# Zero matmuls in the first phase of a four-stage transformer kernel, and its last loads and stores issued from two queues

## The chip, the cores and the metric

The program runs on one core of one Trainium2 chip. The metric is the device time of one execution in microseconds. The core has a matrix engine (TensorE, PE in the profile, PEld for its weight loads), VectorE (DVE), ScalarE (ACT), GpSimd (POOL), and SyncE (SP), which here only issues DMAs. Every engine works through its own instruction list in order and waits on semaphores for the others. DMAs can be issued by SP, ACT and POOL; before the change ACT issues none.

## The reference, cut to what matters

```python
# x: (4, 256, 128) float32, ctx: (4, 512, 128), two gates each for attention and feed-forward
x = x + tanh(g_xattn[0]) * attention_0(layernorm(x), ctx, ctx)     # softmax(scale * q k^T) v
x = x + tanh(g_ffn[0])   * quantised_ffn(layernorm(x))              # int8-like rounding
x = x + tanh(g_xattn[1]) * attention_1(layernorm(x), ctx)           # similarity attention, both ways
x = x + tanh(g_ffn[1])   * mixture_of_experts(layernorm(x))         # 8 experts, top 2, capacity 320
return x
```

The first line is the phase in which TensorE's zeros are put. The last line ends in a sum per token: the residual, the even experts' rows, the odd experts' rows, and the last expert's. The change touches how the pieces of this sum travel.

## The kernel before, in words

The 1,024 tokens are 8 tiles of 128 rows (`NT = 8`), two tiles for each of the 4 batch entries (`TPB = 2`, `NB = 4`). All engines are programmed by hand: the order of the code of an engine is the order in which it runs, and each step waits on named semaphores.

**The head.** SP loads 16 scale rows, two tiles of `x`, the identity, the keys of batch entry 0, and then the rest. POOL fills constants, among them `zero`, a 128x128 tile of zeros that is later stored to HBM (the third increment of `fills_ready`). DVE and ACT normalise. TensorE (`block.tensor`) then does, in this order: a 16-column transpose of the scale rows (L865), `turn_rows_a(0)` (two transposes of normalised tiles), `turn_keys(0)` (four transposes of scaled keys, copied out by ACT in `take_ksT`, L631), `scores_a(0)` and `scores_a(1)` (128x512 matmuls, L883), `turn_rows_a(1)`, `turn_probs("a", 0)`, `turn_keys(1)`, `values_a(0)` and so on. All helpers that transpose have line L854. DVE takes the row maximum of the scores (L1374), then normalises tiles 2 and 3 (L1347), which `turn_rows_a(1)` needs. ACT takes the exponential (L640). A 128x128 float32 matmul leaves two rows in the trace, a transpose one, a score matmul two. `keep_clock`, used in later stages, is a helper of the same kind as the new `zeros`: it multiplies the identity with constants into a bank that nobody reads.

**The tail.** The sums of the experts lie in HBM in `both_rows`, an even half (`even_tok`, residual and even experts) and an odd half. When the last scatter-add of the even half has landed (`added[0]`), SP loads the even half back in four pieces of two tiles, in the order 2, 3, 0, 1 (L422, `back`, shown by the profile as `x<-both_rows`). The semaphore `back_in[1]` covers pieces 2 and 3 together, `back_in[0]` pieces 0 and 1. POOL adds the odd half to each piece in the same order 2, 3, 0, 1 (L597, one increment of `total_pool` each); for pieces 0 and 1 the odd half already holds the last expert's part, which DVE has put there. DVE adds the last expert's part to pieces 0 and 1 first (L1768 and L1769), and then to pieces 2 and 3, each after POOL's add (`total_ready`). SP stores the four pieces in the order 0, 2, 1, 3 (L429), each when its last add is done, and waits for all the stores.

```python
for j in (*range(FINAL_POOL, NB), *range(FINAL_POOL)):   # SP before: loads 2, 3, 0, 1
for j in (0, 2, 1, 3):                                   # SP before: stores
    if j < FINAL_POOL:                                   # FINAL_POOL = 2
        sp.wait_ge(total_pool, NB - FINAL_POOL + j + 1)
    else:
        sp.wait_ge(total_ready, j - FINAL_POOL + 1)
```

Of the kernel before, what the change touches and what calls it, by code (L numbers as in the profile page):

```python
# [25 lines left out]
P = 128  # L26
NB = 4
NT = 8
TPB = NT // NB
# [7 lines left out]
NE = 8  # L37
# [36 lines left out]
def build(nc, x, ctx_keys, ctx_T, small, w_gate, w_up, w_down, w_qv, w12_T, w3_T, c32_in, c16_in, out):  # L74
    x_tok = x.rearrange("b (h p) d -> p (b h) d", p=P)
    out_rows = out.rearrange("b s d -> (b s) d")
    out_tok = out_rows.rearrange("(i p) d -> p i d", p=P)
# [4 lines left out]
    even_tok, odd_tok = (both_rows[n * TOK:(n + 1) * TOK, :].rearrange("(i p) d -> p i d", p=P) for n in range(2))  # L82

    with ExitStack() as stack:
        def sb(name, shape, dt=F32):
            return stack.enter_context(nc.sbuf_tensor(name, shape, dt))

        def sem(name):
            return stack.enter_context(nc.semaphore(name))

        bank = [stack.enter_context(nc.psum_tensor(f"bank{n}", [P, HALF], F32)) for n in range(8)]
# [130 lines left out]
        back, sum7, odd = x2, tq, tqc  # L222
        zero = sb("zero", [P, P])
# [51 lines left out]
        fills_ready, sigexp_done, gates_ready = sem("fills_ready"), sem("sigexp_done"), sem("gates_ready")  # L275
# [29 lines left out]
        out_stored, rows_out = sem("out_stored"), sem("rows_out")  # L305
# [8 lines left out]
        added = [sem("added_even"), sem("added_odd")]  # L314
        odd_back = sem("odd_back")
        yT_psum, yT_ready, added_short = sem("yT_psum"), sem("yT_ready"), sem("added_short")
        total_ready = sem("total_ready")
        last_odd_ready, total_pool = sem("last_odd_ready"), sem("total_pool")
        back_in = [sem(f"back_in{j}") for j in range(NB // 2)]
# [23 lines left out]
        FINAL_POOL = 2  # L343
# [21 lines left out]
        def wsl(k):  # L365

            return slice(k * P, (k + 1) * P) if k < 6 else slice(6 * P, 6 * P + FI)


        @block.sync  # L370
        def _(sp):
            sp.dma_start(xs[:, :], scale_rows).then_inc(rows_in, 16)

            sp.dma_start(x0[:, 0:TPB, :], x_tok[:, 0:TPB, :]).then_inc(x_in, 16)
            sp.dma_start(c32[:, 0:P], c32_in[:, 0:P]).then_inc(ident_in, 16)
            keys_tok = ctx_keys.rearrange("b (j p) d -> p (b j) d", p=P)
            sp.dma_start(keys[:, 0:NJ, :], keys_tok[:, 0:NJ, :]).then_inc(keys_in, 16)
            sp.dma_start(x0[:, TPB:NT, :], x_tok[:, TPB:NT, :]).then_inc(x_rest_in, 16)
            sp.dma_start(keys[:, NJ:NB * NJ, :], keys_tok[:, NJ:NB * NJ, :]).then_inc(keys_rest_in, 16)
            sp.dma_start(sm[:, :], small).then_inc(small_in, 16)  # L380
            sp.dma_start(c32[:, P:N_C32], c32_in[:, P:N_C32]).then_inc(c32_in_s, 16)
            for n, w in enumerate((w_gate, w_up)):
                for c, (r, m) in enumerate(FC):
                    sp.dma_start(wf[0:m, wsl(3 * n + c)], w[r:r + m, :]).then_inc(wf_in, 16)
            sp.dma_start(wf[:, wsl(6)], w_down).then_inc(wf_in, 16)
            sp.dma_start(c16[:, :], c16_in).then_inc(c16_in_s, 16)
            sp.dma_start(keysT[:, :, :], ctx_T).then_inc(keysT_in, 16)
            sp.dma_start(wqv[:, :, :], w_qv.rearrange("(k p) n -> p k n", p=P)).then_inc(wqv_in, 16)
            def load_w12(e):
                if e >= WR:  # L390
                    n = e - WR
                    sp.wait_ge(wl_pool, n + 1) if n < 2 else sp.wait_ge(wl_ready, NF * (n - 1))
                sp.dma_start(w12[:, e % WR, :], w12_T[:, e, :]).then_inc(w12_in[e % WR], 16)

            for e in range(NE):
                if e < WR:
                    load_w12(e)
                sp.dma_start(w3[:, e, :, :], w3_T[:, e, :, :]).then_inc(w3_in, 16)
            sp.wait_ge(fills_ready, 3)
            for i in range(NT):  # L400
                sp.dma_start(odd_tok[:, i, :], zero[:, :]).then_inc(out_stored, 16)
            load_w12(WR)
            load_w12(WR + 1)
            for b in range(NB):
                tiles = slice(b * TPB, (b + 1) * TPB)

                sp.wait_ge(x3_ready, b + 1)
                sp.dma_start(even_tok[:, tiles, :], x3[:, tiles, :]).then_inc(out_stored, 16)

                sp.wait_ge(z_pool["n"], (b + 1) * TPB) if b < POOL_N else sp.wait_ge(z_ready["n"], (b - POOL_N + 1) * TPB)  # L410
                sp.dma_start(z_tok[:, tiles, :], z["n"][:, tiles, :]).then_inc(rows_out, 16)
            for e in range(WR + 2, NE):
                load_w12(e)
            sp.wait_ge(out_stored, 16 * (NB + NT))
            sp.wait_ge(rows_out, 16 * NB)
            sp.wait_ge(added[1], 16 * 2 * (NE // 2 - 1))
            sp.wait_ge(added_short, 16 * (NE // 2 - 1))
            sp.dma_start(odd[:, :, :], odd_tok).then_inc(odd_back, 16)
            sp.wait_ge(added[0], 16 * 2 * (NE // 2))
            for j in (*range(FINAL_POOL, NB), *range(FINAL_POOL)):  # L420
                tiles = slice(j * TPB, (j + 1) * TPB)
                sp.dma_start(back[:, tiles, :], even_tok[:, tiles, :]).then_inc(back_in[j // 2], 16)  # L422
            for j in (0, 2, 1, 3):
                tiles = slice(j * TPB, (j + 1) * TPB)
                if j < FINAL_POOL:
                    sp.wait_ge(total_pool, NB - FINAL_POOL + j + 1)
                else:
                    sp.wait_ge(total_ready, j - FINAL_POOL + 1)
                sp.dma_start(out_tok[:, tiles, :], back[:, tiles, :]).then_inc(out_stored, 16)  # L429
            sp.wait_ge(out_stored, 16 * (2 * NB + NT))  # L430

# [173 lines left out]
        def _(act):  # L605
# [237 lines left out]
            for n, c in enumerate(LAST_ORDER):  # L843
# [2 lines left out]
                act.activation(yhl[rows, c, 0, :], last_out(c)[rows, :], ACT.Copy, scale=ws[rows, c, NE - 1:NE])\  # L846
                    .then_inc(xh_ready, 1)


        @block.tensor  # L850
        def _(pe):
            def transposes(dst, src, n, dt_ident=ident):
                for k in range(n):
                    ins = pe.transpose(dst(k), src(k), dt_ident)  # L854
                return ins

            def keep_clock(n, to):

                for _ in range(n):
                    pe.matmul(bank[to][:, 0:2 * P], ident, c32[:, K_ID:K_ID + 2 * P], start=True, stop=True)  # L860

            pe.wait_ge(ident_in, 16)

            pe.wait_ge(z_ready["rows"], 1)
            pe.transpose(bank[4][:, 0:NB * NJ], zs[:, :], ident[0:NB * NJ, 0:NB * NJ]).then_inc(scolT_ready, 1)  # L865

            def turn_rows_a(b):
                pe.wait_ge(z_ready["a"], (b + 1) * TPB)
                if b:
                    pe.wait_ge(zT_ready["a"], b)  # L870
                transposes(lambda t: ROWS_A[:, t * P:(t + 1) * P],
                           lambda t: z["a"][:, b * TPB + t, :], TPB).then_inc(zT_psum["a"], 1)

            def turn_keys(b):
                pe.wait_ge(ksT_ready, b) if b else pe.wait_ge(ks0_ready, NJ // 2)
                pe.wait_ge(ks_ready, b * NJ + NJ // 2)
                transposes(lambda j: KEYS_A[:, j * P:(j + 1) * P], lambda j: ks[:, b * NJ + j, :], NJ)\
                    .then_inc(ksT_psum, 1)

            def scores(k, i, left, right):  # L880
                if i >= 2:
                    pe.wait_ge(exp_ready[k], i - 1)
                pe.matmul(bank[i % 2][:, :], left[:, i, :], right[:, i // TPB, :], start=True, stop=True)\  # L883
                    .then_inc(scores_ready, 1)

            def turn_probs(k, i):
                pe.wait_ge(exp_ready[k], i + 1)
                if i >= 2:
                    pe.wait_ge(pT_ready[k], i - 1)
                transposes(lambda j: bank[2 + i % 2][:, j * P:(j + 1) * P],  # L890
                           lambda j: probs[:, i % 2, j * P:(j + 1) * P], NJ).then_inc(pT_psum[k], 1)

            def scores_a(i):
                if i % TPB == 0:
                    pe.wait_ge(zT_ready["a"], i // TPB + 1)
                    pe.wait_ge(ksT_ready, i // TPB + 1)
                scores("a", i, zT["a"], ksT)
# [12 lines left out]

            turn_rows_a(0)
            turn_keys(0)
            scores_a(0)
            scores_a(1)
            turn_rows_a(1)
            turn_probs("a", 0)
            turn_keys(1)
# [129 lines left out]
            for i in range(NT + 4):  # L1047
# [33 lines left out]
                if i < NT and t == 1:  # L1081

                    pe.wait_ge(pw_ready, b + 1)
                    for n in range(b * TPB, (b + 1) * TPB):
                        pe.matmul(SMALL[:, S_H + b:S_H + b + 1], z["c"][:, n, :], pw[:, n:n + 1],
                                  start=(n % TPB == 0), stop=(n % TPB == TPB - 1))
# [8 lines left out]
                    for j in range(NJ):  # L1095
                        ins = pe.matmul(bank[4][:, 0:TPB * P], keys[:, b * NJ + j, :],  # L1096
                                        probsT[:, b % 2, j, :, :].rearrange("p t m -> p (t m)"),
                                        start=(j == 0), stop=(j == NJ - 1))
# [20 lines left out]
            for s in range(1, NT):  # L1119
                ins = pe.matmul(bank[0][:, s * NE:NT * NE], ones16, m16[:, 0:(NT - s) * NE], start=False,  # L1120
                                stop=(s == NT - 1))
# [765 lines left out]
```

## Time and profile before

| what | value |
|---|---|
| median of 3 runs | 187.48 us (186.34 to 188.14) |
| profiled execution, its own time | 186.05 us |
| its span, first to last instruction | 184.3 us |
| mean granted TensorE clock | 0.954 |
| PE busy | 153.1 us (83%) |
| DVE busy | 133.1 us (72%) |
| ACT busy | 88.9 us (48%) |
| POOL busy | 84.6 us (46%) |

The span leaves out 1.75 us of the execution's own time. The busy shares are averages over four stages with different limits, so they don't tell what ends the head or the tail; for that the chain of waits and the timeline of those stretches are read. A busy time of PE is modelled at its end, so paces are read from the starts of successive rows, or from a merged row that covers several.

### The profile page before, as it was taken

The numbers are of one execution on the slowest core, as the hardware profiler recorded it, in microseconds if no ns is written. First come the engines' busy times: TensorE is split into PE (matmuls) and PEld (weight loads), VectorE is DVE, ScalarE is ACT, GpSimd is POOL, SyncE is SP. The second block draws the span as 40 slices with busy tenths as digits, with TensorE's granted clock in tenths as the row PEclk, the third lists the DMA queues.
The fourth block names the chain that finished last, engine by engine and source line by source line (L and its number), as shares of the span: only waits on it lengthen the run. The fifth ranks groups of instructions, "written<-read, shape, count | busy, mean of one in ns | idle before, by whom it ended". The sixth has DMA issues, their size and how long they took to land.

```text
span 184.3 us, 2971 instructions
## 1 busy us (share of the span) xinstructions
PE 153.1 (83%) x899; PEld 121.5 (66%) x899; DVE 133.1 (72%) x477; ACT 88.9 (48%) x229; POOL 84.6 (46%) x110
## 2 busy tenths in 40 slices
PE   0589699746459888989999888999999999999970
PEld 0336486622156655867888767799898797898860
DVE  3756876577978998828667999958488786664362
ACT  4334566365723225653662532334566776685210
POOL 2180672604924310101334324058858888867423
PEclk9999999995756999999999999999999999999996
DMA  4999990000330000000012210003343662233844
GB/s 106 301 311 359 359 311 9 2 0 0 114 114 0 7 0 0 0 0 7 25 57 59 60 28 0 0 20 55 41 133 36 158 150 25 22 28 32 141 114 114
DMA packets 17086, 15.19 MB, mean 82 GB/s; under 512 B 1868, under 2 KB 14688, under 8 KB 16944
## 3 DMA queue, kind: packets, MB, share of 16 engines
q1 hardware_dynamic: 14208, 13.31, 23.5%
q0 software_dynamic: 2864, 1.71, 7.9%
q8 instruction: 7, 0.11, 0.2%
q14 instruction: 7, 0.06, 0.1%
HBM read 12.03 MB, written 3.21 MB: 83 GB/s over the span
## 4 chain that ended last, share of the span: by engine, by line
PE 52%; DVE 25%; issue 7%; DMA 5%; ACT 5%; POOL 3%; POOLq 0%; SPq 0%; DVEq 0%; ACTq 0%
PE bank L883 6%; PE bank L1238 6%; PE bank L854 5%; PE bank L1202 4%; PE bank L1208 4%; PE bank L1203 4%; PE bank L907 3%; PE bank L1096 3%; POOL both_rows L580 3%; PE bank L860 3%; PE bank L1153 3%; DMA both_rows<-x,idx_s 2%; DVE h L1469 2%; DVE oh L1694 2%; PE bank L1215 2%
## 5 line engine op out<-in xcount | busy, mean ns | idle before, releaser
L580 POOL DMA_INDIRECT both_rows<-x,idx_s x14 | 22.4, 1599 | 4.7 <-issue 4.0
L1816 DVE TENSOR_TENSOR room<-bank,probsT 128x320 f32<-128x320 f32 x32 | 15.5, 489 | 12.1 <-ACT probsT L822 11.9
L1202 PE MATMUL bank<-xhl,whl 128*128 128x320 f32 x64 | 22.0, 352 | 1.0 <-ACT xhl L777 0.7
L822 ACT ACTIVATE probsT<-bank 128x320 f32<-128x320 f32 x32 | 13.9, 438 | 17.2 <-PE bank L1208 17.2
L1203 PE MATMUL bank<-xhl,whl 128*128 128x320 f32 x64 | 19.2, 308 | 0.0
L860 PE MATMUL bank<-c 128*128 128x256 f32 x56 | 15.9, 434 | 0.0
L559 POOL DMA_INDIRECT keys<-z_rows,idx_g x11 | 11.3, 1024 | 9.8 <-DVE ws L1728 6.8
L1208 PE MATMUL bank<-xhl,whl 128*128 128x320 f32 x64 | 14.5, 311 | 0.0
L1202 PEld LDWEIGHTS bank<-xhl,whl 128*128 128x128 f32 x64 | 12.0, 188 | 2.7 <-ACT xhl L777 1.0
L860 PEld LDWEIGHTS bank<-c 128*128 128x128 f32 x56 | 11.5, 216 | 1.6
L1203 PEld LDWEIGHTS bank<-xhl,whl 128*128 128x128 f32 x64 | 12.1, 188 | 0.4
L883 PE MATMUL bank<-room,zT_a 128*128 128x512 f32 x16 | 10.0, 728 | 2.3 <-issue 1.4
L1238 PE MATMUL bank<-room,w 128*128 128x320 f32 x40 | 11.7, 434 | 0.0
L907 PEld LDWEIGHTS bank<-keys,probsT 128*128 128x128 f32 x64 | 7.9, 191 | 4.5 <-ACT probsT L648 4.0
L1208 PEld LDWEIGHTS bank<-xhl,whl 128*128 128x128 f32 x64 | 10.6, 188 | 0.3 <-DVE xhl L1782 0.3
L907 PE MATMUL bank<-keys,probsT 128*128 128x128 f32 x64 | 9.0, 283 | 1.9 <-ACT probsT L648 1.9
L640 ACT ACTIVATE probs<-bank,nmax_a 128x512 f32<-128x512 f32 x8 | 5.5, 687 | 10.3 <-DVE nmax_a L1374 10.3
L854 PE MATMUL bank<-c,probs 128*128 128x128 f32 x64 | 10.0, 280 | 0.3 <-ACT probs L640 0.3
L648 ACT ACTIVATE probsT<-bank 128x512 f32<-128x512 f32 x16 | 9.5, 592 | 1.1 <-PE bank L854 1.0
L1374 DVE TENSOR_REDUCE nmax_a<-bank 128x1 f32<-128x512 f32 x8 | 5.5, 689 | 5.8 <-PE bank L883 5.8
L1799 DVE TENSOR_TENSOR whl<-w,whl 128x256 fp32r<-128x256 f32 x24 | 9.0, 417 | 0.0
L1238 PEld LDWEIGHTS bank<-room,w 128*128 128x128 f32 x40 | 7.2, 189 | 2.6 <-DVE room L1816 0.6
(287 smaller groups left out, 393.5 us busy)
## 6 DMA issues: line engine op xcount, KB each, us to landing
w<-w_T SPq DMA_DIRECT2D x8, 512.0 KB, 3.6
w<-w_T SPq DMA_DIRECT2D x8, 256.0 KB, 8.3
keysT<-ctx_T SPq DMA_DIRECT2D x1, 1024.0 KB, 7.2
keys<-ctx_keys SPq DMA_DIRECT2D x1, 768.0 KB, 6.8
both_rows<-zero SPq DMA_DIRECT2D x8, 64.0 KB, 6.3
both_rows<-x_wt SPq DMA_DIRECT2D x4, 128.0 KB, 1.8
z_rows<-z_a SPq DMA_DIRECT2D x4, 128.0 KB, 2.0
tqc<-both_rows SPq DMA_DIRECT2D x1, 512.0 KB, 4.6
```

The costliest lines, as they stand in the source:

```text
L559: pool.indirect_dma_start(rows, None, z_rows, bass.IndirectOffsetOnAxis(ap=idx, axis=0))\
L580: pool.indirect_dma_start(both_rows, bass.IndirectOffsetOnAxis(ap=idx, axis=0), rows, None, bounds_check=2 * TOK - 1, oob_is_err=False, co ...
L822: act.activation(silu[:, n % 2, :], bank[2 * (n % 2)][:, 0:CAP], ACT.Silu).then_inc(silu_e, 1)
L854: ins = pe.transpose(dst(k), src(k), dt_ident)
L860: pe.matmul(bank[to][:, 0:2 * P], ident, c32[:, K_ID:K_ID + 2 * P], start=True, stop=True)
L883: pe.matmul(bank[i % 2][:, :], left[:, i, :], right[:, i // TPB, :], start=True, stop=True)\
L907: ins = pe.matmul(bank[4 + n % 2][:, 0:P], probsT[:, b % 2, j, t, :], keys[:, b * NJ + j, :], start=(j == 0), stop=(j == NJ - 1))
L1202: pe.matmul(dst, whl[:, e % 2, 0, cols], xhl[:, e % 2, 0, :], start=True, stop=False)
L1203: pe.matmul(dst, whl[:, e % 2, 1, cols], xhl[:, e % 2, 0, :], start=False, stop=False)
L1208: ins = pe.matmul(dst, whl[:, e % 2, 0, cols], xhl[:, e % 2, 1, :], start=False, stop=True)
L1238: ins = pe.matmul(YT[:, :], w3[:, e, c, :], he[:, e % 2, c, :], start=(c == 0), stop=(c == NF - 1))
L1816: dve.tensor_tensor(he[:, e % 2, c, :], bank[2 * (n % 2) + 1][:, 0:CAP], silu[:, n % 2, :], ALU.mult)\
```

## The change

TensorE gets 14 matmuls of the tile `zero` with itself, 128x128 float32, into `bank[5]`, whose first use by the program comes later on the same engine: 6 as soon as `zero` is filled, 2 behind the transpose of the scale rows, 2 behind `turn_keys(0)` and 4 behind `scores_a(1)`. In the tail SP keeps the loads of pieces 2 and 0 and the stores of pieces 0 and 1; ACT, behind its last activation, issues the loads of pieces 3 and 1 and the stores of pieces 2 and 3. SP and ACT wait for the same semaphores as SP did before.

```diff
--- before.py
+++ after.py
@@ -417,15 +417,12 @@
             sp.wait_ge(added_short, 16 * (NE // 2 - 1))
             sp.dma_start(odd[:, :, :], odd_tok).then_inc(odd_back, 16)
             sp.wait_ge(added[0], 16 * 2 * (NE // 2))
-            for j in (*range(FINAL_POOL, NB), *range(FINAL_POOL)):
+            for j in (2, 0):
                 tiles = slice(j * TPB, (j + 1) * TPB)
                 sp.dma_start(back[:, tiles, :], even_tok[:, tiles, :]).then_inc(back_in[j // 2], 16)
-            for j in (0, 2, 1, 3):
+            for j in range(FINAL_POOL):
                 tiles = slice(j * TPB, (j + 1) * TPB)
-                if j < FINAL_POOL:
-                    sp.wait_ge(total_pool, NB - FINAL_POOL + j + 1)
-                else:
-                    sp.wait_ge(total_ready, j - FINAL_POOL + 1)
+                sp.wait_ge(total_pool, NB - FINAL_POOL + j + 1)
                 sp.dma_start(out_tok[:, tiles, :], back[:, tiles, :]).then_inc(out_stored, 16)
             sp.wait_ge(out_stored, 16 * (2 * NB + NT))
 
@@ -846,6 +843,14 @@
                 act.activation(yhl[rows, c, 0, :], last_out(c)[rows, :], ACT.Copy, scale=ws[rows, c, NE - 1:NE])\
                     .then_inc(xh_ready, 1)
 
+            act.wait_ge(added[0], 16 * 2 * (NE // 2))
+            for j in (3, 1):
+                tiles = slice(j * TPB, (j + 1) * TPB)
+                act.dma_start(back[:, tiles, :], even_tok[:, tiles, :]).then_inc(back_in[j // 2], 16)
+            for j in range(FINAL_POOL, NB):
+                tiles = slice(j * TPB, (j + 1) * TPB)
+                act.wait_ge(total_ready, j - FINAL_POOL + 1)
+                act.dma_start(out_tok[:, tiles, :], back[:, tiles, :]).then_inc(out_stored, 16)
 
         @block.tensor
         def _(pe):
@@ -859,10 +864,18 @@
                 for _ in range(n):
                     pe.matmul(bank[to][:, 0:2 * P], ident, c32[:, K_ID:K_ID + 2 * P], start=True, stop=True)
 
+            def zeros(n):
+
+                for _ in range(n):
+                    pe.matmul(bank[5][:, 0:P], zero[:, :], zero[:, :], start=True, stop=True)
+
+            pe.wait_ge(fills_ready, 3)
+            zeros(6)
             pe.wait_ge(ident_in, 16)
 
             pe.wait_ge(z_ready["rows"], 1)
             pe.transpose(bank[4][:, 0:NB * NJ], zs[:, :], ident[0:NB * NJ, 0:NB * NJ]).then_inc(scolT_ready, 1)
+            zeros(2)
 
             def turn_rows_a(b):
                 pe.wait_ge(z_ready["a"], (b + 1) * TPB)
@@ -910,8 +923,10 @@
 
             turn_rows_a(0)
             turn_keys(0)
+            zeros(2)
             scores_a(0)
             scores_a(1)
+            zeros(4)
             turn_rows_a(1)
             turn_probs("a", 0)
             turn_keys(1)
```

Two places are shown in the order of instructions. The first is the start of TensorE's list. Names: `c` is the constants with the identity, `zs` the 16 scale rows, `z_a` normalised rows, `room` the scaled keys and their transposes, `zT_a` turned rows. Before:

```order
L865 MATMUL bank<-c,zs 128x16
L854 MATMUL bank<-c,z_a 128x128 x2
L854 MATMUL bank<-c,room 128x128 x4
L883 MATMUL bank<-room,zT_a 128x512 x2
L854 MATMUL bank<-c,z_a 128x128 x2
L854 MATMUL bank<-c,probs 128x128 x4
```

And TensorE's list in the changed kernel, whose line numbers are higher (L870 is the new helper):

```order
L870 MATMUL bank<-zero 128x128 x6
L877 MATMUL bank<-c,zs 128x16
L870 MATMUL bank<-zero 128x128 x2
L859 MATMUL bank<-c,z_a 128x128 x2
L859 MATMUL bank<-c,room 128x128 x4
L870 MATMUL bank<-zero 128x128 x2
L896 MATMUL bank<-room,zT_a 128x512 x2
L870 MATMUL bank<-zero 128x128 x4
L859 MATMUL bank<-c,z_a 128x128 x2
L859 MATMUL bank<-c,probs 128x128 x4
```

Nothing of the program's own work has changed its place; the four groups of zeros stand between the pieces.

The second place is the end of SP's list, with the semaphores that each DMA waits for. Before:

```order
L418 DMA tqc<-both_rows 128x8x128 [waits added_odd,added_short,rows_out,out_stored]
L422 DMA x<-both_rows 128x2x128 [waits added_even]
L422 DMA x<-both_rows 128x2x128 x3
L429 DMA out<-x 128x2x128 [waits total_pool]
L429 DMA out<-x 128x2x128 [waits total_ready]
L429 DMA out<-x 128x2x128 [waits total_pool]
L429 DMA out<-x 128x2x128 [waits total_ready]
```

In the changed kernel the end of SP's list, and behind it the end of ACT's:

```order
L422 DMA x<-both_rows 128x2x128 [waits added_even]
L422 DMA x<-both_rows 128x2x128
L426 DMA out<-x 128x2x128 [waits total_pool] x2
L843 ACTIVATE zhl<-bank,ws 128x128 [waits y_psum] x2
L849 DMA x<-both_rows 128x2x128 [waits added_even]
L849 DMA x<-both_rows 128x2x128
L853 DMA out<-x 128x2x128 [waits total_ready] x2
```

Two loads and the two stores that wait for DVE have moved from SP to the end of ACT's list.

## Rows read from the trace of the kernel before

**Rows 1.** Span and mean granted clock of the core.
```profile
core 0: 184.3 us, clock 0.954
```

**Rows 2.** Chain that ended last, the head (start us, us, what).
```profile
6.07 0.69 PE bank L854 x2
6.84 1.10 PE bank L854 x4
...
8.71 2.06 PE bank L883 x2
10.79 0.69 DVE nmax_a L1374
...
12.23 0.72 DVE z_a L1347 x2
...
22.11 1.10 PE bank L883 x2
```

**Rows 3.** Timeline of PE, merged (start us, us, what, [idle before <- releaser]).
```profile
4.98 0.26 PE L865 MATMUL bank<-c,zs 16*128 16x16 f32 x1 [4.98 <-DVE zs L1356]
...
8.71 3.75 PE L883 MATMUL bank<-room,zT_a 128*128 128x512 f32 x4 [0.78 <-ACT room L631]
13.01 0.69 PE L854 MATMUL bank<-c,z_a 128*128 128x128 f32 x2 [0.55 <-DVE z_a L1347]
...
14.08 0.60 PE L854 MATMUL bank<-c,room 128*128 128x128 f32 x4
...
23.05 1.05 PE L907 MATMUL bank<-keys,probsT 128*128 128x128 f32 x8
23.94 0.60 PE L854 MATMUL bank<-c,probs 128*128 128x128 f32 x4
...
43.16 0.58 PE L966 MATMUL bank<-room,wguT 128*128 128x512 f16 x1 [2.48 <-DVE room L1458]
...
52.62 0.79 PE L950 MATMUL bank<-c,am_h 128*128 128x128 f32 x2 [4.27 <-DVE am_h L1443]
```

**Rows 4.** Windows, PE alone (from:to, us, busy (records), granted clock, DMA share, GB/s).
```profile
10.00:14.00 4.00, 3.45 (x9) 1.00 0.99 314
...
47.00:47.50 0.50, 0.50 (x2) 0.50 0.00 0
48.00:48.50 0.50, 0.34 (x2) 1.00 1.13 123
...
57.00:57.50 0.50, 0.50 (x3) 0.50 0.00 0
58.50:59.00 0.50, 0.38 (x7) 1.00 0.00 0
```

**Rows 5.** Timeline of POOL in the head.
```profile
1.21 0.20 POOL L448 MEMSET zero<- 128x128 f32 x1
...
10.08 4.18 POOL L459 TENSOR_SCALAR room<-keys,scol 128x128 f32<-128x128 f32 x12 [3.38 <-DMA keys<-ctx_keys]
```

**Rows 6.** Timeline of the tail, all engines.
```profile
174.80 1.01 ACT L846 ACTIVATE zhl<-bank,ws 64x128 fp32r<-64x128 f32 x3 [2.23 <-PE bank L1215]
...
175.48 1.91 SPq L422 DMA_DIRECT2D x<-both_rows  x4
...
178.32 2.77 POOL L597 TENSOR_TENSOR x<-x,tqc 128x256 f32<-128x256 f32 x4 [5.51 <-DMA x<-both_rows]
...
180.33 0.42 DVE L1769 TENSOR_TENSOR x<-bank,tq 128x256 f32<-128x256 f32 x1
180.44 1.96 SPq L429 DMA_DIRECT2D out<-x  x4
```

**Rows 7.** Chain that ended last, one piece of the tail.
```profile
175.90 2.29 DMA x<-both_rows
```

**Rows 8.** DMA issues: KB each, median us from issue to landing.
```profile
out<-x SPq DMA_DIRECT2D x4, 128.0 KB, 2.0
```

**Rows 9.** Costliest groups, POOL's indirect DMAs (busy us, mean ns).
```profile
L580 POOL DMA_INDIRECT both_rows<-x,idx_s x14 | 22.4, 1599 | 4.7 <-issue 4.0
```

## The prediction

> **What bounds the kernel now.** I read the spans first: 184.3 us from first to last instruction [rows 1], in an execution of 186.05 us, so 1.75 us lie around the span. That execution is 1.43 us faster than the median of the runs shown (187.48), which themselves spread over 1.8 us; I make the sum against the profiled execution and take the difference off the median.
>
> No one engine is the bound, so I read the chain of waits. In the head it goes through TensorE: two transposes at 6.07, four at 6.84, the first score matmul from 8.71 to 10.77, then DVE's row maximum at 10.79 and on to the normalising at 12.23 [rows 2]. The same shapes later are twice as fast: a score matmul takes 2.06 us at 8.71 and 1.10 us at 22.11 [rows 2], and four transposes take 1.10 us at 6.84 [rows 2] and 0.60 at 23.94 [rows 3]. So TensorE works at the lower of its levels, 1.2 GHz, in the head, although the granted clock is printed as 1.00 there [rows 4]; the pace of the rows decides. At 14.08 four transposes already take 0.60 [rows 3], the full pace.
>
> The timeline of the tail shows the other place. SP issues four loads in 1.91 us from 175.48; POOL cannot begin until 178.32, adds four pieces without a gap until 181.09, and SP issues four stores in 1.96 us from 180.44 [rows 6]. A store lands 2.0 us after its issue [rows 8]. The last issue begins at about 180.44 + 3/4 x 1.96 = 181.91 and lands at 183.9, just ahead of the end of the span. DVE's last piece was ready at 180.75 [rows 6], so it waited 1.16 us for its turn on SP.
>
> **The tail, step by step.** Loads: pieces 2 and 3 are both wanted before POOL's first add. The second load began at 175.90 and landed 2.29 us later [rows 7]. ACT's last activation ends at 175.81 [rows 6]; its first load is issued somewhere between 175.5 (if the DMA is not held up behind that activation) and 175.85. At the same time to land, POOL starts 0.05 to 0.4 us earlier. Pieces 0 and 1 follow 0.5 us later at most and are needed only after two adds of 0.7 us, so they stay hidden; without that cover each tenth of lateness would cost a tenth.
>
> POOL is then done at 180.7 to 181.05 instead of 181.09. SP stores piece 1 at once, not behind a third store: it lands at 182.7 to 183.05. DVE's piece 3 is ready at 180.75 as before, since DVE's eight additions follow one another and not POOL; ACT stores it at 180.77, and it lands at 182.8. So the end moves from 183.9 to between 182.8 and 183.05: a gain of 0.85 to 1.1 us, and I take 0.95. Nothing is queued behind ACT's new waits: they are the last of its list. The price of an issue on ACT stands in no row. From below it costs nothing more than on SP (0.49 each, 1.96 / 4 [rows 6]); from above I take POOL's indirect DMA, 1.60 us [rows 9]. ACT's are the same direct DMAs as SP's, so I take 0.49, and keep 1.60 for a rival.
>
> The Trainium skill (DMA: Bandwidth & Descriptors, Issuing engines are not separate DMA queues) says that issuing from several engines saves only the time on the sequencer. By that rule nothing but issue time is gained here, two places in the row of stores, about 1 us; the rows above give the same bound in another way, and no run here shows yet whether two queues land as fast as one.
>
> **The head, step by step.** The 14 zeros are 28 rows of the 128x128 kind. Eight such rows take 1.05 us at full pace [rows 3], so 0.13 a row, 0.26 a matmul at most; at half pace I take 0.22 a row, from the spacing of the first transposes (0.69 and 1.10 us for two and four, the last one's drain of about 0.45 included), so 0.44 a matmul. Where they stand:
> - Six wait only for the tile of zeros, filled at 1.41 [rows 5]: 1.5 to 4.2 us. The next piece starts at 4.98 [rows 3]. Hidden.
> - Two from about 5.1 to 5.95; the next transposes start at 6.07. Hidden, or 0.1 late.
> - Two behind the keys' transposes, 0.5 to 0.9 us, in an idle stretch of 0.78 us while ACT copies [rows 3]. Hidden, or 0.1 late.
> - Four behind the second score matmul, 0.9 us at full pace, 1.75 at half. The matmuls end at 8.71 + 3.75 = 12.46, and the next transposes wait for DVE until 13.01 [rows 3]. At full pace the second score ends sooner and they are hidden; at half pace they run to 14.0 or later and cost about 1.0.
>
> What they give depends on when the pace doubles. If it does before 6.8, the chain saves 0.50 on the keys' transposes and 0.96 on the first score, 1.46 in all; the faster transposes at 6.07 are hidden, since the keys come no sooner. Behind that the chain is DVE, ACT and PE passing work, which moves as a whole. The nearest thing that cannot move is POOL's scaling of the later keys: it starts at 10.08, held by a load, 0.35 us a tile [rows 5], so the second batch entry's four are done at 11.5, and their transposes, 14.08 now [rows 3], would come at 12.6 even with the whole 1.46. If the pace doubles at T between 8.71 and 10.77, only the rest of the first score is halved: about (10.5 - T) / 2, from 0.9 down to 0.
>
> When is T? In this trace the pace doubled three times. TensorE began to work without a break at 8.71, 43.16 and 52.62 [rows 3]; the pace was full by 14.08 in the first case, and the granted clock changed between 47.0 and 48.5 in the second and 57.0 and 59.0 in the third [rows 4], about 4 to 6 us behind each start. In the changed kernel TensorE works from 1.5 to 4.2, pauses 0.8 us and goes on from about 5.1 almost without a break. Counted from 5.1, T is 9 to 11; counted from 1.5, it is 5.5 to 7.5. In the trace of before a pause of 0.77 us, ahead of 8.71, did not leave the count running from 6.07, or the pace would have doubled before 12.5. So the later one is likelier; I take T = 9.6 and 0.45 us.
>
> The Trainium skill (TensorE: Matmul & The Clock Gate, What's actually happening) says that the slow clock is the default and activity releases it; the halved paces above agree, by 2.06 against 1.10 us. The same page says that the penalty of this ramp is under 1% of a typical kernel; by it the whole of the change to the head would be under 1.9 us, and my upper bound from rows is 1.46.
>
> **The sum.** 0.95 + 0.45 = 1.4 us less: 186.05 - 1.4 = 184.65 on the scale of the profiled execution, 187.48 - 1.4 = **186.1** on that of the median.
>
> **The rivals.**
> - The early clock: the pause of 0.8 us doesn't count, and T is before 6.8. Then 1.46 + 0.95 = 2.4 less, 185.1. For it speaks that TensorE is busy in most of the time from 1.5 on; against it the pause of similar length in the trace of before. Chance 0.32.
> - The zeros don't raise the clock sooner, because multiplying zeros doesn't count or the pauses reset it. Then the last four run at half pace in front of `turn_rows_a(1)`: 1.0 lost, 0.95 won, 187.5. No row shows a matmul of zeros; the later stage's idle multiplications are of the identity with constants. Chance 0.10.
> - The tail's second queue brings only half or less, because the four pieces share the same transfers and land later together: 0.45 in the head and about 0.2 in the tail, 186.8. Against it: all four loads were in flight together before, too. Chance 0.11.
> - Slower: an issue on ACT costs as much as POOL's, 1.60 us. Pieces 3 and 1 then land 1.2 and 1.6 us later, POOL and behind it DVE's last two pieces wait for them, and ACT's second store begins at about 182.7 and lands at 185.9: 2.0 lost in the tail, 0.45 won in the head, 189.0. It decides from about 0.8 us an issue on, where the tail's gain is gone. Chance 0.05.
>
> **How the numbers follow.** The forecast case has 0.42 and its own spread, 185.4 to 186.8, from T (0.9 to 0) and the tail (0.85 to 1.1). A median of three runs of this kernel lies some 0.5 us to either side, since single runs spread by 1.8. 8 times in 10 the time is then between 184.5 and 187.5: the early clock is inside but for its lowest tail, the useless zeros in half, the dear ACT issue outside. About 1% (1.9 us) is what a measurement of this kernel can tell from no change. Faster by more means below 185.6: most of the early clock and the lowest part of the forecast, 0.37. Slower by more means above 189.35: part of the last rival, 0.04. The rest is 0.59.
>
> **What would show it.** The first score matmul's two rows: 2.06 us long if nothing changed, 1.1 if the clock was early, in between if T is near 9.6; and the starts of the DVE rows behind them. The first transposes of the second turn at 13.01 should come sooner by the same; if they wait for the zeros, TensorE's idle time in front of them is gone and they come later. In the tail POOL's first add should follow 0.05 to 0.4 us sooner behind the last scatter, SP's and ACT's stores overlap, and the last issue come 1 us sooner after POOL's end. I would be wrong on the whole if the stages between gave the shift back: if the work from 14 to 175 us got longer by as much as the head got shorter.

## The result, and the profile after

| | before | changed |
|---|---|---|
| median | 186.46 us (17 runs, 185.75 to 189.03) | 185.39 us (17 runs, 184.64 to 185.79) |
| span of the profiled execution | 184.3 us | 183.1 us |

The ratio is 0.993 with a 95% interval of 0.9911 to 0.995: faster, by less than 1%. The median of before over 17 runs is 1.0 us lower than that of the three runs the prediction started from. Some executions of the kernel before take one to two per cent longer (2 of these 17 took 189.0 us); the ratios, here and below, leave such executions out, the medians don't, and none of the changed kernel's 41 on three occasions is above 186.15 us.

The span, and then TensorE's timeline of the head in the changed kernel (start us, us, what; L870 is `zeros`, L859 the transposes, L896 the scores):

```profile
core 0: 183.1 us, clock 0.955
```
```profile
1.47 2.93 PE L870 MATMUL bank<-zero 128*128 128x128 f32 x12 [1.47 <-POOL zero L445]
5.03 0.26 PE L877 MATMUL bank<-c,zs 16*128 16x16 f32 x1 [0.64 <-DVE zs L1371]
5.22 1.22 PE L870 MATMUL bank<-zero 128*128 128x128 f32 x4
6.23 0.63 PE L859 MATMUL bank<-c,z_a 128*128 128x128 f32 x2
6.90 1.09 PE L859 MATMUL bank<-c,room 128*128 128x128 f32 x4
7.78 1.06 PE L870 MATMUL bank<-zero 128*128 128x128 f32 x4
8.76 2.33 PE L896 MATMUL bank<-room,zT_a 128*128 128x512 f32 x4
10.93 1.05 PE L870 MATMUL bank<-zero 128*128 128x128 f32 x8
12.51 0.44 PE L859 MATMUL bank<-c,z_a 128*128 128x128 f32 x2 [0.53 <-DVE z_a L1362]
...
21.58 1.10 PE L896 MATMUL bank<-room,zT_a 128*128 128x512 f32 x2 [1.39 <-issue]
```

The keys' transposes still take 1.09 us at 6.90, half pace, as in [rows 2]. The two scores together take 2.33 us where they took 3.75 [rows 3]: the pace doubled inside the first of them. The kept trace has the moments at which the granted clock changed; the first of them is the rise in the head, at 9.53 us here and at 13.79 before. The last four zeros run at full pace (8 rows in 1.05 us) and end before the second turn, which still waits 0.53 us for DVE. The fifth score comes at 21.58 where it came at 22.11 [rows 2], 0.53 us earlier, and that shift reaches the tail: DVE's additions there begin 0.56 us earlier. POOL's last scatter-add and DVE's first addition, before and then changed:

```profile
171.26 1.55 POOL L580 DMA_INDIRECT both_rows<-x,idx_s  x1 [0.30 <-issue]
177.47 0.42 DVE L1768 TENSOR_TENSOR tq<-bank,tqc 128x256 f32<-128x256 f32 x1 [1.27 <-PE bank L1279]
```
```profile
170.70 1.55 POOL L577 DMA_INDIRECT both_rows<-x,idx_s  x1 [0.30 <-issue]
176.91 0.42 DVE L1783 TENSOR_TENSOR tq<-bank,tqc 128x256 f32<-128x256 f32 x1 [1.27 <-PE bank L1294]
```

The tail, all engines (ACTq and SPq are the DMA issues of the two queues), with the two groups of stores and of loads as the DMA view lists them (KB each, median us from issue to landing):

```profile
174.24 0.76 ACT L843 ACTIVATE zhl<-bank,ws 64x128 fp32r<-64x128 f32 x2 [2.23 <-PE bank L1230]
174.37 0.89 SPq L422 DMA_DIRECT2D x<-both_rows  x2
...
174.69 0.45 ACTq L849 DMA_DIRECT2D x<-both_rows  x1
174.90 0.36 ACT L843 ACTIVATE zhl<-bank,ws 128x128 fp32r<-128x128 f32 x1
...
177.41 2.78 POOL L594 TENSOR_TENSOR x<-x,tqc 128x256 f32<-128x256 f32 x4 [5.16 <-DMA x<-both_rows]
...
179.41 1.26 ACTq L853 DMA_DIRECT2D out<-x  x2
179.53 1.06 SPq L426 DMA_DIRECT2D out<-x  x2
```
```profile
x<-both_rows SPq DMA_DIRECT2D x2, 128.0 KB, 2.5
x<-both_rows ACTq DMA_DIRECT2D x2, 128.0 KB, 2.8
out<-x ACTq DMA_DIRECT2D x2, 128.0 KB, 2.2
out<-x SPq DMA_DIRECT2D x2, 128.0 KB, 2.4
```

POOL's first add comes 3.04 us behind SP's first load (2.84 in [rows 6]), and the span ends 5.69 us behind that add (184.3 - 178.32 = 5.98 before). So the loads got 0.20 slower and the stores 0.29 faster: 0.09 us together. The rest of the shift lies ahead of the moved DMAs: POOL's last scatter-add, from its start to SP's first load behind it, took 3.67 us here and 4.22 before. Nothing in the change aims at it; whether the change has a part in it isn't shown. Of the 1.2 us of span, 0.56 are the head's, 0.55 that scatter's, 0.09 the tail's.

### The profile page after: what moved, and what is told of

Same layout as the page of the kernel before. It is cut to its first block, busy times and chain, and to the rows that moved or that the text cites. A ratio compares the mean times of both kernels' runs of the same rounds, so it can differ in the third digit from the quotient of the medians.

```text
span 183.1 us, 3027 instructions
## 1 busy us (share of the span) xinstructions
PE 156.5 (85%) x927; PEld 126.2 (69%) x927; DVE 133.2 (73%) x477; ACT 88.8 (48%) x229; POOL 84.6 (46%) x110
## 3 DMA queue, kind: packets, MB, share of 16 engines
q1 hardware_dynamic: 13120, 12.79, 22.5%
## 4 chain that ended last, share of the span: by engine, by line
PE 59%; DVE 25%; issue 5%; ACT 5%; DMA 3%; POOLq 1%; POOL 1%; SPq 0%; DVEq 0%; ACTq 0%
PE bank L1253 6%; PE bank L896 6%; PE bank L1217 5%; PE bank L1223 5%; PE bank L859 4%; PE bank L1218 4%; PE bank L920 3%; PE bank L1111 3%; PE bank L1230 3%; PE bank L1168 3%; PE bank L865 3%; DVE h L1484 2%; PE bank L1245 2%; DVE oh L1709 2%; DVE nmax_a L1389 1%
## 5 line engine op out<-in xcount | busy, mean ns | idle before, releaser
L859 PE MATMUL bank<-c,probs 128*128 128x128 f32 x64 | 9.9, 277 | 0.3 <-ACT probs L637 0.3
L896 PE MATMUL bank<-room,zT_a 128*128 128x512 f32 x16 | 8.6, 630 | 1.5 <-issue 1.4
```

## The experiments

The theory after the result: the head gives what the prediction priced, by when the clock rises; the tail gives much less than 0.95 us. The rivals: nearly all of it from the head, or from the tail's loads. Each half was put alone into the kernel before, and then each half of the tail.

**The zeros alone.**

```diff
+            pe.wait_ge(fills_ready, 3)
+            zeros(6)
...
+            zeros(2)   # behind the scale rows, and 2 behind turn_keys(0)
...
+            zeros(4)   # behind scores_a(1); the tail is that of before
```

> The kernel before with the 14 zero matmuls alone, loads and stores of the tail as before. Theory A (head and tail each give their part): 0.5 us less than before (ratio 0.997), between 0 and 0.95 by when the clock rises; first score matmul between 1.1 and 2.06 us. Rival H (the head gives nearly all of it): 1.0 us less. Rival T (all from the tail): no change.

Measured: 186.49 us (12 runs, 184.96 to 187.83) against 186.78 (37 runs), ratio 0.9997 (0.9967 to 1.0028). In its profile the two scores take 1.95 us at 8.78 and the fifth score comes at 21.15, 0.96 us earlier than before: the full halving of the first score. The clock rose at 8.60. The head gains what was priced in this execution, but the ratio can't tell it from nothing; it leaves room for theory A's 0.5 us, not for rival H's 1.0. The twelve times fall into two groups: five of 184.96 to 185.92 us, with a granted clock of 0.953 to 0.962 over the run, and seven of 186.31 to 187.83 us, with 0.946 to 0.952. The kernel before's 27 runs with a clock of 0.953 or more all lie above the first group (185.96 to 187.89). That comparison was chosen after the fact; it is a hint, not a measurement of the gain.

**The two queues alone.** Diff: that of the changed kernel without `zeros`.

> The kernel before with the two queues in the tail alone, no zeros. Theory A: 0.6 us less than before (ratio 0.997), since a store landed 0.2 to 0.4 us later than the 2.0 of before where two queues store at once. The prediction's sum said 0.95. Rival T: 1.1 less. Rival H: no change. First score matmul 2.06 us as before.

Measured: 186.05 us (12 runs) against 186.78, ratio 0.9988 (0.9958 to 1.0018). Rival T's 1.1 us is outside the interval; theory A's 0.6 is inside, and so is no change. The fifth score is at 22.16, as before. POOL's first add comes 3.13 us behind SP's first load, the end 5.58 behind the add.

The ratios of the two halves multiply to 0.9985, while those of the whole change are 0.9915 to 0.993. That the times of the halves don't add up to that of the whole stays open.

**Only the loads, and only the stores, on two queues.**

```diff
 # loads_two, SP (ACT: loads 3, 1; stores 0, 2, 1, 3 stay on SP)
-            for j in (*range(FINAL_POOL, NB), *range(FINAL_POOL)):
+            for j in (2, 0):
 # stores_two, SP (ACT: stores 2, 3; loads 2, 3, 0, 1 stay on SP)
-            for j in (0, 2, 1, 3):
+            for j in range(FINAL_POOL):
```

> The kernel before with only the four loads of the tail split over SP and ACT; the stores all from SP in the old order. Theory A: no change within 0.2 us, as the ACT load lands 2.6 us after its issue and not 2.3, and POOL starts about 2.85 to 3.05 us behind SP's first issue, as before (2.84). Rival L (the loads carry the tail's gain): 0.3 to 0.4 less.

Measured: 187.51 us (12 runs), ratio 1.0009 (0.9973 to 1.0044): no change, as theory A said, but the ACT loads landed 3.1 us after their issue and POOL started 3.15 behind SP's, later than it said. The profiled execution took 189.03 us and its clock rose only at 17.48; the tail's stretches come behind that.

> The kernel before with only the four stores split over SP and ACT; the loads all from SP. Theory A: 0.6 to 0.8 us less than before, all of the tail's gain. Rival L: 0.3 to 0.5 less.

Measured: 187.36 us (12 runs), ratio 1.0035 (1.0007 to 1.0064): 0.1 to 1.2 us slower, against both expectations. Its times fall into two groups, 185.94 to 186.17 us and 187.29 and more; what makes the second isn't shown. So no time shows a gain of the tail, and what follows rests on stretches of the profiles, one execution each. They are steadier than the times, since the clock of the middle stages doesn't enter them. From SP's first load to POOL's first add, and from there to the end of the span:

| profile | loads on | load to add | stores on | add to end |
|---|---|---|---|---|
| before | SP | 2.84 | SP | 5.98 |
| head_only | SP | 2.80 | SP | 5.97 |
| loads_two | both | 3.15 | SP | 5.93 |
| stores_two | SP | 3.05 | both | 5.50 |
| tail_only | both | 3.13 | both | 5.58 |
| changed | both | 3.04 | both | 5.69 |
| changed, again | both | 3.11 | both | 5.57 |
| changed, third | both | 3.05 | both | 5.51 |
| long_best (below) | SP | 3.30 | both | 5.58 |
| long_best, again | SP | 3.18 | both | 5.49 |

The three kernels below that have only zeros added (early_zeros, late_zeros, four_zeros) keep the tail of before: 2.80, 2.76 and 2.88 us to the add, 5.93, 5.93 and 5.96 from it. So all seven profiles with stores on both queues end 5.49 to 5.69 us behind the add, the six with stores on SP 5.93 to 5.98: the stores give 0.4 us there. But 0.3 us of it is lost in front: POOL starts 2.76 to 2.88 us behind the load in the five profiles in which ACT issues no DMA, and 3.04 to 3.30 in the eight in which it issues any, also in the three that load from SP alone. So the split of the loads gives nothing, and it isn't shown to be what delays POOL; why the loads land later in all eight stays open. From SP's first load to the end, the tail takes 8.69 to 8.84 us with everything on SP and 8.56 to 8.73 with both on two queues: a net gain of about 0.1 us.

The landing of the stores seems to depend on how close the two queues issue (the views of the stores' lines, SP's and ACT's, in tail_only):

```profile
L426 SPq DMA_DIRECT2D out<-x x2: 378/378/378, 180.6 to 181.3; - x2
...
DMA to landing us min/median/max: 2.0/2.0/2.1
```
```profile
L853 ACTq DMA_DIRECT2D out<-x x2: 384/399/414, 180.2 to 181.0; - x2
...
DMA to landing us min/median/max: 1.9/2.0/2.0
```

Here the pairs lie 0.34 to 0.45 us apart (180.19 and 180.64, 180.98 and 181.32) and land in 2.0 us. In the changed kernel's profile they lie 0.03 to 0.12 apart and landed in 2.2 (ACT) and 2.4 (SP); in its second profile they lie about 0.2 and 0.3 apart and landed in 2.0 and 2.2. That is a relation of few points, not a proof.

**Which zeros matter.** First the changed kernel again, then pieces of the zeros in the kernel before.

> The changed kernel once more, beside the kernel before on this chip. Theory A (the zeros bring the clock up at 8 to 11 us and, more, keep away the runs in which it comes up at 15 us or later, which cost the kernel before 1.5 to 3 us; the tail gives only 0.2 us): median 1 us or more below that of before, highest run below 188, and in the profile POOL's first add 2.9 to 3.2 us behind SP's first load, the span's end 5.5 to 5.7 behind POOL's first add. Rival (the 1.07 us measured first was luck of the clock): within 0.5 us of before.

Measured: 185.26 us (12 runs, 184.09 to 186.15) against 187.20 (29 runs), ratio 0.9916 (0.9882 to 0.995). The rival of mere luck falls, and the highest run is below 188, as theory A said. The clock rose at 4.71. This profile is the early case that the prediction gave 0.32. TensorE's timeline:

```profile
5.25 0.71 PE L870 MATMUL bank<-zero 128*128 128x128 f32 x4
6.21 0.44 PE L859 MATMUL bank<-c,z_a 128*128 128x128 f32 x2 [0.24 <-DVE z_a L1362]
6.99 0.63 PE L859 MATMUL bank<-c,room 128*128 128x128 f32 x4 [0.34 <-POOL room L456]
7.45 0.61 PE L870 MATMUL bank<-zero 128*128 128x128 f32 x4
8.39 1.96 PE L896 MATMUL bank<-room,zT_a 128*128 128x512 f32 x4 [0.33 <-ACT room L628]
...
20.95 1.10 PE L896 MATMUL bank<-room,zT_a 128*128 128x512 f32 x2 [1.38 <-issue]
```

The second group of zeros already runs at full pace at 5.25, the keys' transposes take 0.63 us; the fifth score comes at 20.95, 1.16 us before that of [rows 2].

```diff
 # early_zeros: zeros(6) and the first zeros(2) only; late_zeros: the second zeros(2) and zeros(4) only
```

> The kernel before with only the first 6 and 2 zeros, tail as before. Theory A: the pause between the keys' transposes and the scores is back, the clock rises later than in the changed kernel in most runs, between 8.5 and 13 us, or early, before 7; 0.2 to 0.5 us less than before. If only the first eight matter: as head_only.

Measured: 186.00 us (12 runs), ratio 0.995 (0.9915 to 0.9984): 0.9 us less, more than the 0.2 to 0.5 expected. Its profile suggests what the two zeros behind the keys are for. TensorE's timeline, then windows of PE alone (us, busy (records), granted clock, DMA share, GB/s):

```profile
5.20 0.71 PE L865 MATMUL bank<-zero 128*128 128x128 f32 x4
6.16 0.44 PE L854 MATMUL bank<-c,z_a 128*128 128x128 f32 x2 [0.25 <-DVE z_a L1355]
6.94 0.63 PE L854 MATMUL bank<-c,room 128*128 128x128 f32 x4 [0.34 <-POOL room L459]
8.35 3.65 PE L891 MATMUL bank<-room,zT_a 128*128 128x512 f32 x4 [0.78 <-ACT room L631]
...
21.70 1.10 PE L891 MATMUL bank<-room,zT_a 128*128 128x512 f32 x2 [1.38 <-issue]
```
```profile
7.00:8.00 1.00, 0.57 (x4) 1.00 1.15 332
8.00:9.00 1.00, 0.65 (x1) 0.69 1.17 299
9.00:10.00 1.00, 1.00 (x2) 0.50 1.05 298
10.00:11.00 1.00, 1.00 (x2) 0.50 0.99 191
11.00:12.00 1.00, 1.00 (x2) 0.60 0.86 186
```

The clock rose at 4.97, and after pauses of 0.25, 0.34 and 0.78 us it fell again to 0.50, between 8 and 9 us, so that both scores ran at half pace. The fifth score came at 21.70: of 1.46 us only 0.41 were left. In the profile of after_again, with zeros in the last of these pauses, the granted clock stayed at 1.00. These are one execution each, so it isn't shown that the zeros made the difference.

> The kernel before with only the 2 zeros behind the keys' transposes and the 4 behind the second score, tail as before. Theory A: the clock rises at 10 to 12 us, too late for the first score matmul (2.06 us), so the first part of the head gains nothing, but the late rises at 15 us are away: fifth score at 22.0 to 22.2, 0 to 0.3 us less than before in the lower runs. Rival (the four zeros at half pace delay the second turn): up to 1.0 us more, second turn's transposes later than 13.1.

Measured: 186.31 us (12 runs, 185.90 to 187.83), ratio 0.9977 (0.9944 to 1.001). Scores at half pace (3.67 us at 8.80), clock up at 12.25, fifth score at 22.32, each a little later than theory A said. The second turn came at 13.25, later than the rival's 13.1, though the four zeros ran at full pace (8 rows in 1.05 us at 12.30). Without the first eight, the head gains nothing in this execution.

> The kernel before with only the 4 zeros behind the second score, tail as before. By the prediction's price they cost up to 1.0 us where they run at half pace in front of the second turn: 0 to 0.5 us more than before in the median. Theory A (they also bring the clock up before the second turn, and keep the late rises away): 0 to 0.5 us less, no head in which the values matmuls take 2.08 us.

Measured: 186.54 us (12 runs) against 186.41 (23 runs), ratio 1.0007 (0.9972 to 1.0042). Neither the 0.5 us more nor the 0.5 less is told from no change, but the price of 1.0 us isn't there in the profile. TensorE's timeline:

```profile
8.76 3.75 PE L888 MATMUL bank<-room,zT_a 128*128 128x512 f32 x4 [0.78 <-ACT room L631]
12.30 1.29 PE L865 MATMUL bank<-zero 128*128 128x128 f32 x8
13.43 0.38 PE L854 MATMUL bank<-c,z_a 128*128 128x128 f32 x2
```

The clock rose at 12.79, while they ran (8 rows in 1.29 us, not 1.75); DVE's tile was ready at about 13.18, so they cost 0.25 us at most. That the zeros raised it isn't shown: without any zeros it rose at 11.96 (stores_two), 12.34 (tail_only), 13.79 (before) and 17.48 (loads_two). The values matmuls take 1.16 us.

**An unbroken start.** The tile of zeros filled first, nine zeros instead of six, the other eight as in the change; loads all on SP, stores on both queues.

```diff
+            pool.memset(zero[:, :], 0.0).then_inc(zero_ready, 1)   # ahead of POOL's other fills
...
+            pe.wait_ge(zero_ready, 1)
+            zeros(9)
...
```

> The changed kernel with the tile of zeros filled first and nine zero matmuls instead of six, so that TensorE works almost without a pause from 1.0 us on, and all four loads back on SP, only the stores on two queues. Theory A: the clock is up before 7.5 us, first score matmul 1.1 us long, fifth score at 20.6 to 20.9 (22.1 before, 21.6 in the changed kernel); 1.8 us less than before, 0.6 to 0.9 less than the changed kernel. Rival (zeros count only together with other work, or a pause is no matter): as the changed kernel.

> The changed kernel a third time, to stand beside long_best2 on the same chip. Theory A: 1.0 to 1.9 us less than before, no run above 188.

> long_best once more beside the changed kernel. Theory A (an unbroken start saves the whole 1.46 us in every run, where the changed kernel saves 0.5 to 1.2): fifth score at 20.6 to 20.9, median 0.3 to 0.7 us below that of the changed kernel. Rival (the changed kernel is as early in most runs): within 0.2 us.

Measured: 184.93 us (6 runs, 184.34 to 185.66), ratio 0.9886 (0.984 to 0.9931); on the second occasion 184.61 us (6 runs, 183.95 to 184.74), ratio 0.9872 (0.9824 to 0.9921), beside 185.45 us (12 runs, 183.74 to 186.12), ratio 0.9915 (0.9878 to 0.9953), for the changed kernel, 1.6 us less, within what was expected of it. TensorE's timeline of the second:

```profile
0.98 4.21 PE L865 MATMUL bank<-zero 128*128 128x128 f32 x18 [0.98 <-POOL zero L440]
5.12 0.28 PE L872 MATMUL bank<-c,zs 16*128 16x16 f32 x1
5.33 0.81 PE L865 MATMUL bank<-zero 128*128 128x128 f32 x4
6.15 0.44 PE L854 MATMUL bank<-c,z_a 128*128 128x128 f32 x2
6.92 0.63 PE L854 MATMUL bank<-c,room 128*128 128x128 f32 x4 [0.34 <-POOL room L455]
...
20.78 1.10 PE L891 MATMUL bank<-room,zT_a 128*128 128x512 f32 x2 [1.38 <-issue]
```

In both profiles the keys' transposes take 0.63 us, the clock rose at 6.46 and 5.56, and the fifth score comes at 20.65 and 20.78, 1.3 to 1.5 us earlier than before. But in the first of them (185.66 us, the highest of its six) the middle gave 1.3 us back: DVE's additions of the tail begin 156.63 us behind the fifth score, not 155.36 as before, and the clock fell once more on the way (window of PE):

```profile
65.00:70.00 5.00, 5.00 (x20) 0.71 0.00 0
```

The changed kernel's third profile, by contrast, had the clock up only at 10.64, near the end of the first score (the scores take 2.86 us at 8.82), and its fifth score came at 22.37, no gain: 0.26 us later than before, of which 0.23 lie in DVE's steps from the row maximum to the normalising (10.85 to 12.52; 10.79 to 12.23 before [rows 2]). This version is the lowest on both occasions, by 0.3 and 0.8 us in the medians (expected: 0.6 to 0.9, then 0.3 to 0.7), though the intervals against before overlap those of the changed kernel. It differs from the changed kernel in the loads as well, so only the stretch of the head speaks for the unbroken start.

Over all profiles, the clock rose at 4.71 to 10.64 us in the seven that have zeros from the start of TensorE's list, and at 11.96 to 17.48 in the six that have none there. That the early zeros bring the rise forward is the best shown result of these runs.

## Why the prediction was right, step by step

- **The time.** 186.1 was predicted, 184.5 to 187.5 as the range, and no change beyond 1% as the likeliest (0.59). Measured 185.39, faster by 0.7%. The sum was 1.4 us; the medians differ by 1.07, the spans by 1.2. The prediction's base, the median of three runs, was 1.02 us too high and its gain 0.33 us too large; the two errors partly cancel, which is luck.
- **The clock of the head.** Right, and close: T was taken as 9.6 and the gain as 0.45. In the profile the clock rose at 9.53, and the chain came 0.53 us earlier. The prediction's formula for the gain, (10.5 - T) / 2, gives 0.49 there; it gives 0.95 for head_only (T = 8.60), where 0.96 was measured, and nothing for the changed kernel's third profile (10.64), which gained nothing. So the mechanism holds, not only the number. That T was hit within 0.1 is luck, as it differs by 6 us between three profiles of this kernel. The rival of an early clock was real too, as one of three profiles of the changed kernel shows (1.16 us), and the case of no gain as well (the third). What I called one of several cases is a draw from run to run.
- **Where the zeros are hidden.** Right for the first six (they end at 4.4, ahead of 5.03). The second and third groups made the next piece 0.16 and 0.05 us late (6.23 for 6.07, 8.76 for 8.71), where hidden or 0.1 was said. The last four were free.
- **Zeros that don't raise the clock.** Refuted: in after_again TensorE had done nothing but multiply zeros, save one 16-column transpose, when it ran at full pace at 5.25.
- **The four zeros at half pace.** The price was too high: 0.25 us at most where 1.0 was said, in four_zeros, where the clock rose while they ran. No profile shows all four at half pace.
- **The tail.** This is the term that was mis-sized: 0.95 predicted, about 0.1 measured from SP's first load to the end, in the profile and over all of them. Three steps of it failed. POOL was to start 0.05 to 0.4 us earlier, at the same time to land; it started 0.20 later, as the loads landed in 2.5 and 2.8 us instead of 2.4. Behind that start, DVE was taken to follow its own eight additions and not POOL; but its last two pieces wait for POOL's adds, and where POOL is late they do (0.23 us in loads_two, 0.41 in the second profile of long_best). The last issue did come earlier, 2.81 us behind POOL's start instead of 3.59, as worked out. But its landing was taken as 2.0 us, and where two stores were issued within 0.12 us of each other it was 2.2 to 2.4; and in tail_only, where it was 2.0, the end of the span came 0.7 us behind SP's last wait instead of 0.4. So 0.8 us of issue became 0.3 to 0.5 behind POOL's start, and with the later start 0.1.
- **The page's rule.** The Trainium skill (DMA: Bandwidth & Descriptors, Issuing engines are not separate DMA queues) says that several issuing engines save only the sequencer's time, as all transfers run on the same engines. The traces agree: 0.8 us of issue saved, and part of it given back in landing.
- **ACT's price of an issue.** Right: 0.38 to 0.49 us, as on SP, and not POOL's 1.60. The first was even issued at 174.69, before ACT's last activation began at 174.90. It still came 0.32 us behind SP's first load (174.37), which waits for the same semaphore; where ACT was further on, as in tail_only, both came at 175.39.
- **What made up for the tail.** The profiled spans differ by 1.2 us, near the sum, because POOL's last scatter landed 0.55 us sooner in that execution; no term of the sum has it, so that is luck. It took 3.76 and 3.99 us in the changed kernel's other profiles and 3.94 to 4.35 in those of all other kernels; whether the changed kernel's lower values are more than chance isn't shown.

What stays open is why the head's clock rises where it does: the same kernel gave three starts of the fifth score, 20.95, 21.58 and 22.37 us. An earlier and unbroken start of the zeros went with early ones in both of its profiles (20.65 and 20.78); what decides it otherwise, the runs don't show. Open is also where the rest of the time comes from: head and tail account for some 0.6 us of the first profile, while the ratios say 1.3 to 1.6.

## What to carry to other kernels

A cold start of TensorE is paid on whatever chain runs through it first, and matmuls of a tile of zeros, placed where the engine would wait anyway, can buy part of it back. In this kernel only those at the start of TensorE's list went with an earlier rise of the clock, and in one execution the clock fell again behind pauses that other zeros fill. A gain won early can also be lost again in a later stage. Moving DMA issues to a second queue gained less here than the issue time that it took off the first, 0.1 us net of 0.8: price the landing of the transfers too. Where single runs spread by more than the change, compare stretches of the profile between two fixed instructions.

## What the runs showed of the hardware that was not expected

- The clock column of the windows reads 1.00 from the start until the first change that the trace has, also where the rows run at half pace: the changed kernel's keys' transposes take 1.09 us at 6.90 in a window that says 1.00, though the clock rose only at 9.53. In early_zeros a later fall is recorded, and the column then agrees with the pace.
- After the clock had risen in early_zeros it fell again between 8 and 9 us, though TensorE's longest pause since 5.20 had been 0.78 us.
- A DMA on ACT's queue was issued 0.21 us before the activation ahead of it in program order began (174.69 and 174.90).
- 128 KB stores from two queues landed in 2.0 us when issued 0.34 us or more apart (tail_only), and in 2.2 and 2.4 when issued 0.03 to 0.12 us apart (the changed kernel).
- In every profile in which ACT issues any DMA, POOL's first add came 3.04 to 3.30 us behind SP's first load, and 2.76 to 2.88 where it issues none, also where the loads themselves are all SP's.
